# Threshold search of an expert-choice router: the candidate held as a lower part and a rise

### Which function is being tuned?

```python
k = n_tok // E                      # 4096 // 8 = 512
xf = x.reshape(n_tok, h)
logits = xf @ Wr + br
Sm = jax.nn.softmax(logits, axis=-1)
G_t, idx_t = jax.lax.top_k(Sm.T, k)
G = G_t.T
idx = idx_t.T
tokens = xf[idx]
...
y = jnp.zeros_like(xf).at[idx].add(G[..., None] * out)
```

### What does the change do?

The candidate is no longer a single number but a lower part, kept in turn in two columns of `low`, and a `rise`. The comparison joins both per partition (by maximum in the exponent phase, by addition in the mantissa phase) and compares the result with the data in one scalar_tensor_tensor, with the lower part broadcast over the 256 columns. The next lower part, and in the exponent phase the value that a successful test would give, are computed between the comparison and the wait for TensorE's sum. After the sum one instruction, the test, writes the new rise. Between the two phases, and ahead of the first one, the setup differs by some small instructions.

```diff
--- before.py
+++ after.py
@@ -1562,7 +1562,8 @@
         probT = sb("probT", [P, 2 * P])
         ge = sb("ge", [P, 2 * P], BF16)
         count = sb("count", [P, 1], BF16)
-        thr = sb("thr", [P, 1])
+        low = sb("low", [P, 2])
+        rise = sb("rise", [P, 1])
         base = sb("base", [P, 1])
         cand = sb("cand", [P, 1])
         kept = sb("kept", [P, 1])
@@ -1685,34 +1686,46 @@
             link(nc.vector.reciprocal(top[:, :], top[:, :]))
             nc.vector.tensor_tensor(logit[:, :, :], logit[:, :, :], top[:, :].unsqueeze(2).broadcast_to([P, TILES, EXPERTS]), ALU.mult).then_inc(prob_ready, 1)
 
-            link(nc.vector.memset(thr[:, :], 2.0 ** -126))
-            link(nc.vector.tensor_scalar(cand[:, :], thr[:, :], 2.0 ** EXP_STEPS[0], None, ALU.mult))
+
+
+            at = lambda k: low[:, k % 2:k % 2 + 1]
+            link(nc.vector.memset(at(0), 2.0 ** (EXP_STEPS[0] - 126)))
+            link(nc.vector.memset(rise[:, :], 0.0))
             dve.wait_ge(prob_turned, 1)
             link(nc.vector.tensor_copy(probT[:, :], psC[:, 0:2 * P]))
 
-            def at_or_above(k):
-                nc.vector.tensor_scalar(ge[:, :], probT[:, :], cand[:, 0:1], None, ALU.is_ge, ALU.add,
-                                        accum_out=count[:, 0:1]).then_inc(counted, 1)
+            def at_or_above(k, start, more, join):
+                nc.vector.scalar_tensor_tensor(ge[:, :], start.broadcast_to([P, 2 * P]), more, probT[:, :], join, ALU.is_le,
+                                               accum_out=count[:, 0:1]).then_inc(counted, 1)
+
+            def enough(k, step_, into):
                 dve.wait_ge(summed, k + 1)
-                link(nc.vector.scalar_tensor_tensor(kept[:, :], psC[:, 0:1], float(CAPACITY), cand[:, :], ALU.is_ge, ALU.mult))
+                link(nc.vector.scalar_tensor_tensor(into, psC[:, 0:1], float(CAPACITY), step_, ALU.is_ge, ALU.mult))
 
             with nc.allow_low_precision(reason="counts of at most 256 are exact in bfloat16"):
                 for k in range(len(EXP_STEPS)):
-                    at_or_above(k)
-                    if k + 1 < len(EXP_STEPS):
-                        link(nc.vector.tensor_scalar(cand[:, :], kept[:, :], thr[:, 0:1], 2.0 ** EXP_STEPS[k + 1], ALU.max, ALU.mult))
-                    link(nc.vector.tensor_tensor(thr[:, :], thr[:, :], kept[:, :], ALU.max))
-                link(nc.vector.tensor_scalar(base[:, :], thr[:, :], 0.5, None, ALU.mult))
+                    last = k + 1 == len(EXP_STEPS)
+                    at_or_above(k, at(k), rise[:, 0:1], ALU.max)
+                    up, down = (0, 1) if last else (EXP_STEPS[k + 1], EXP_STEPS[k + 1])
+                    link(nc.vector.tensor_scalar(cand[:, :], at(k), rise[:, 0:1], 2.0 ** up, ALU.max, ALU.mult))
+                    link(nc.vector.tensor_scalar(at(k + 1), at(k), rise[:, 0:1], 2.0 ** -down, ALU.max, ALU.mult))
+                    enough(k, cand[:, :], rise[:, :])
+                first = len(EXP_STEPS)
+                link(nc.vector.tensor_tensor(at(first + 1), at(first), rise[:, :], ALU.max))
+                link(nc.vector.tensor_scalar(base[:, :], at(first + 1), 0.5, None, ALU.mult))
                 link(nc.vector.tensor_scalar(steps[:, :], powers[:, :], base[:, 0:1], None, ALU.mult))
-                link(nc.vector.tensor_tensor(cand[:, :], thr[:, :], steps[:, 0:1], ALU.add))
+                link(nc.vector.tensor_copy(at(first), at(first + 1)))
+                link(nc.vector.tensor_copy(rise[:, :], steps[:, 0:1]))
                 for k in range(MANTISSA):
-                    at_or_above(len(EXP_STEPS) + k)
-                    if k + 1 < MANTISSA:
-                        link(nc.vector.scalar_tensor_tensor(cand[:, :], kept[:, :], thr[:, 0:1], steps[:, k + 1:k + 2], ALU.max, ALU.add))
-                    else:
-                        link(nc.vector.tensor_tensor(cand[:, :], kept[:, :], thr[:, :], ALU.max))
-                    link(nc.vector.tensor_tensor(thr[:, :], thr[:, :], kept[:, :], ALU.max))
-                at_or_above(ROUNDS - 1)
+                    n = first + k
+                    at_or_above(n, at(n), rise[:, 0:1], ALU.add)
+                    down = min(k + 1, MANTISSA - 1)
+                    link(nc.vector.scalar_tensor_tensor(at(n + 1), at(n), rise[:, 0:1], steps[:, down:down + 1], ALU.add, ALU.subtract))
+                    enough(n, steps[:, k:k + 1], rise[:, :])
+                n = ROUNDS - 1
+                at_or_above(n, at(n), rise[:, 0:1], ALU.add)
+                link(nc.vector.tensor_tensor(cand[:, :], at(n), rise[:, :], ALU.add))
+                enough(n, cand[:, :], kept[:, :])
             nc.vector.tensor_copy(thr_rep[:, :], kept[:, 0:1].broadcast_to([P, P])).then_inc(thr_ready, 1)
             dve.wait_ge(thr_turned, 1)
             wide = psC[:, 0:EXPERTS].unsqueeze(1).broadcast_to([P, TILES, EXPERTS])
```

### Where does the old version spend its time?

One profiled execution on the slowest core, in us unless ns is written; L12 is line 12 of the kernel. 1 busy time (PEld: TensorE's weight loads), 2 busy tenths in 40 slices (PEclk: granted clock), 3 DMA queues, 4 the chain that ended last, 5 costly groups with the idle time before them and its releaser, 6 DMA issues. The chain is left out here.

```text
span 3587.9 us, 109837 instructions
## 1 busy us (share of the span) xinstructions
PE 3200.2 (89%) x44034; PEld 1943.1 (54%) x44036; DVE 2503.4 (70%) x5307; ACT 2074.2 (58%) x3153; POOL 1105.7 (31%) x1378
## 2 busy tenths in 40 slices
PE   3695899999999999999999999999944978789978
PEld 1574555555655555655555655555523756444446
DVE  6412787888788788688878787878845128465567
ACT  2121487887588788578878767878821211344421
POOL 1522333333333333333333333333313335100015
PEclk7698999999999999999999999999976989899989
DMA  4333000000000000000000000000032340000001
GB/s 150 89 76 71 1 3 3 1 1 4 15 3 1 3 1 2 16 3 2 1 3 1 4 3 4 1 1 3 3 104 68 83 87 22 1 1 0 0 1 47
DMA packets 74529, 79.38 MB, mean 22 GB/s; under 512 B 14608, under 2 KB 69312, under 8 KB 74304
## 3 DMA queue, kind: packets, MB, share of 16 engines
q1 hardware_dynamic: 62080, 60.08, 5.4%
q0 software_dynamic: 12288, 17.05, 2.9%
HBM read 51.68 MB, written 29.62 MB: 23 GB/s over the span
## 5 line engine op out<-in xcount | busy, mean ns | idle before, releaser
L1055 PE MATMUL at_logits<-at_k_hi,at_q_hi 128*128 128x512 f16 x2048 | 781.5, 382 | 28.9 <-issue 15.9
L933 ACT ACTIVATE at_p_full<-at_logits,at_nmax,at_iscale 128x1024 f32<-128x1024 f32 x512 | 617.8, 1207 | 301.2 <-DVE at_nmax L669 296.1
L1055 PE MATMUL at_logits<-at_k_lo,at_q_hi 128*128 128x512 f16 x2048 | 776.9, 379 | 0.0
L1055 PE MATMUL at_logits<-at_k_hi,at_q_lo 128*128 128x512 f16 x2048 | 776.7, 379 | 0.0
L874 POOL TENSOR_TENSOR at_q_lo<-at_q_full,at_q_hi 128x256 f16<-128x256 f32 x512 | 344.4, 673 | 1160.0 <-DVE at_q_hi L658 1155.7
L682 DVE SCALAR_TENSOR_TENSOR at_p_lo<-at_p_full,at_rsum,at_p_hi 128x1024 f16<-128x1024 f32 x512 | 657.0, 1283 | 8.5 <-ACT at_p_hi L939 6.8
L939 ACT ACTIVATE at_p_hi<-at_p_full,at_rsum 128x1024 f16<-128x1024 f32 x512 | 597.7, 1167 | 11.8 <-DVE at_rsum L677 11.8
L943 ACT COPY at_a<-at_mixed 128x512 f32 (+1 forms) x1024 | 544.5, 586 | 13.6 <-PE at_mixed L1071 13.6
L664 DVE TENSOR_REDUCE at_top<-at_logits 128x1 f32<-128x512 f32 x512 | 353.2, 690 | 210.3 <-PE at_logits L1055 176.0
L1067 PEld LDWEIGHTS at_mixed<-at_wp_hi,at_p_hi 64*128 64x128 f16 x8192 | 357.6, 95 | 235.5 <-ACT at_a L943 184.7
L1067 PE MATMUL at_mixed<-at_wp_hi,at_p_hi 64*128 64x64 f16 x8192 | 418.0, 191 | 14.9 <-ACT at_a L943 11.6
(11 more groups left out here) (269 smaller groups left out, 4419.8 us busy)
## 6 DMA issues: line engine op xcount, KB each, us to landing
moe_x_wdown<-in_W_down SPq DMA_DIRECT2D x16, 640.0 KB
rows_scratch<-moe_r_rows SPq DMA_DIRECT2D x2, 4224.0 KB, 15.0
moe_x_wup<-in_W_up SPq DMA_DIRECT2D x8, 682.0 KB, 5.1
moe_r_x<-in_x SPq DMA_DIRECT2D x8, 512.0 KB, 9.5
at_x<-x_scratch SPq DMA_DIRECT2D x4, 1024.0 KB, 5.4
x_scratch<-at_x SPq DMA_DIRECT2D x32, 128.0 KB, 1.7
moe_r_x<-x_scratch SPq DMA_DIRECT2D x8, 512.0 KB, 9.0
last_x_residual<-x_scratch SPq DMA_DIRECT2D x8, 512.0 KB, 8.9
```

The lines of the kernel that those rows point to most:

```text
L933: nc.scalar.activation(p_full[:, slot % 2, :], psL[:, slot % 2, :], ACT.Exp, bias=nmax[:, slot:slot + 1], scale=iscale[:, 0:1], accum_out= ...
L1055: last = nc.tensor.matmul(psL[:, slot % 2, keys], left[:, slot, c, :], right[:, c, keys], start=k == 0, stop=k == 5)
```

### What were the times without the change?

| what | value |
|---|---|
| time, median of 3 | 3587.18 us (3587.16 to 3590.49) |
| the profiled execution, own time | 3589.68 us |
| the profiled execution, span | 3587.9 us |
| busy in the span: TensorE, VectorE, ScalarE, GpSimd | 89%, 70%, 58%, 31% |
| comparisons L1694 in the whole kernel | 62, 479 ns each |
| accumulator reads L1694 | 62, 85 ns each |
| VectorE idle before L1697, for TensorE's sum L1819 | 17.5 us in 62 times |
| first comparison of the first search starts | 51.82 us |
| two comparisons of the mantissa phase start | 63.56 and 64.97 us |
| last test L1697 of the first search starts | 95.36 us |
| write of the routed rows to DRAM, from issue to landing | 14.3 us (first), 15.7 us (second) |
| granted TensorE clock, 51.30 to 95.00 us | 0.50 |

### What was expected?

The prediction took a serial VectorE-TensorE loop as the bound; per search 9.9 us (mantissa) plus 1.3 (exponent) less 0.4 (between phases) gave 10.8, both searches 21.6, hence 3565.6 us, range 3560 to 3573.

### What happened to the run time?

Change in run time: -0.6%.

The changed kernel takes 3566.97 us (median of 4, 3565.44 to 3567.58) against 3587.47 us before (median of 4, 3587.16 to 3590.49): 20.5 us less. The ratio is 0.994, with a 95% interval from 0.9923 to 0.9958. The profiled execution spans 3565.8 us.

The account below looks back on a forecast made before the run.

Parts of the forecast that it names:

- what bounds the searches: Both searches: a serial loop between VectorE and TensorE sets their length; saving 10.8 us in one search, 21.6 us in both.
- the comparison costs hardly more in its new form: Comparison as scalar_tensor_tensor over 256 elements with broadcast operand: estimated 485 ns, as now (0.48 us).
- The danger named for the other side: Comparison with accumulation costs twice its 0.48 us: 30 us added against 21.6 saved, ending at 3595.6 us; chance of slower 0.04.
- the mantissa term: Mantissa rounds of each search: a round falls from 1.41 to 0.98 us, saving 9.9 us over 23 rounds.
- The rival: Follow-up forecast, mantissa rounds: update between comparison and test holds VectorE or its memory; round stays 1.05 us; no chance given.
- the reason why the update fits: Mantissa round: lower part's update (0.22 us plus 0.04 gap) fits VectorE's 0.28 us idle after the accumulator read almost exactly.
- the exponent rounds: Exponent phase: two updates and gaps, 0.50 us, against 0.28 idle; round takes 1.19 us, six rounds save 1.3 us.
- The step between the phases: Between exponent and mantissa phases: two more small instructions cost 0.4 us.
- the seventh round: Last exponent round of a search: saves nothing.

### Why was the prediction right, and where it was off?

**Main cause.** The kernel got 20.5 us faster (3587.47 to 3566.97 us, ratio 0.994, interval 0.9923 to 0.9958) because each round of the serial loop between VectorE and TensorE got shorter: the two threshold searches fell from 87.1 to 67.6 us, 19.4 us of the 20.5. In a mantissa round (1.41 us before) one of two small updates is gone and the other has moved into the time in which VectorE waits for TensorE's sum. With that update put back behind the sum, and a single wait ahead of the test, a round took 1.225 us, so the instruction that is gone is worth 0.19 us. With the update in the wait, and still a single wait ahead of the test, a round took 0.967 us, so the overlap is worth 0.26 us. The change as it was made gives 0.08 us of this back and runs at 1.05 us.

**Right: what bounds the searches.** The prediction held that nothing but the loop of VectorE and TensorE sets the length of the two searches. What was saved on VectorE's timeline, 19.4 us, appeared at the end, where 20.5 us were measured and 21.6 forecast (3565.6 us forecast, 3566.97 measured).

**Right: the comparison costs hardly more in its new form.** The comparison became a scalar_tensor_tensor with a broadcast operand. It was put at 485 ns from a broadcast operation of 424 ns and 60 ns for an operand read per partition, and 485 ns were measured, against 479 before. The danger named for the other side, that this form with an accumulation costs twice as much, did not appear. The sum put the accumulation at nothing without a row for it, and the agreement bears that out; no run took the two terms apart.

**Off: the size of the mantissa term.** The prediction took 0.98 us for a mantissa round and 9.9 us saved per search. The round took 1.05 us and the 23 rounds saved 23 x 0.364 = 8.4 us. The failing step is that the wait for TensorE's sum would end in the same 0.77 us after the comparison, whatever else the test has to wait for. The test has two waits now, and the one for the sum became an instruction of its own ahead of it, as its records in the trace show; from the modelled end of the matmul to the test it takes 0.12 us instead of 0.04. Exchanging the two waits, with the same work in the same order, made the wait for the update the separate one and brought the round to 0.97 us; leaving only one wait gave 0.97 us too; and adding a second wait that was long fulfilled to the kernel before lengthened its round from 1.41 to 1.48 us and its searches by 4.6 us (the whole kernel by 6.8). The rival, that the update itself delays the test, is thereby ruled out.

The Trainium skill, Perfetto Trace Analysis, section Per-engine timelines, describes such a difference: an instruction of VectorE is decoded and pushed into a wait queue before its semaphore is ready, while an instruction that the sequencer handles alone waits in the sequencer, which fetches and decodes the next one only afterwards. By that description a late wait in an instruction of its own puts the decoding of the test behind the event, and the three runs agree with it (0.07 to 0.08 us). The Trainium skill, Advanced Engine Details and Errata, section Network/Comms, gives 50 to 100 ns for a sequencer's reading of a semaphore; the measured 70 to 80 ns lie within, but no run here shows that it is this reading that takes the time.

**Off: the reason why the update fits.** The prediction let the update of the lower part start when the comparison's accumulator read had ended, 0.49 us into the round, so that it would fill the idle 0.28 us almost exactly. In the trace it starts together with that read, 0.41 us in, and ends at 0.63, ahead of the matmul's modelled end at 0.74. So it had room to spare.

**Off the other way: the exponent rounds.** For the same reason the two updates there end earlier than was assumed. A round took 1.10 us instead of the forecast 1.19, and the six rounds saved 1.9 us per search (with the first, which took 1.48 us before and 1.11 after) instead of 1.3. The step between the phases, with the seventh round, grew from 1.81 to 2.13 us, 0.3 us where 0.4 was taken. Two errors nearly cancel there: one instruction more runs between the phases, not two (0.19 us), and the seventh round's test, taken as unchanged, starts 0.90 instead of 0.77 us in, behind its two updates.

**The sum.** In the first search, 1.9 - 0.3 + 8.4 - 0.1 (the separate wait ahead of the last test) = 9.9 us, as measured (43.54 to 33.65), against the forecast 10.8. In the second search one mantissa round took 1.40 us instead of 1.05, so only 9.5 us were saved. It is the 25th round in both profiles of the changed kernel, and why it is long was not tested. So the searches saved 2.2 us less than forecast, and that the time came within 1.4 us of the forecast is in part luck: errors of both signs stand in the sum, and the whole kernel gained 1.1 us more than its searches did, in stretches that the change does not touch and that scatter by 3 to 4 us from one execution to another.

### What carries over to other kernels?

In a serial loop between two engines, look for work that does not depend on the other engine's answer and place it between the request and the wait: here an update of 0.22 us vanished from each round, while behind the wait it cost 0.26 us. When an instruction that follows a hand-over needs two waits, count the wait instructions as well as the work. In these kernels the instruction carried the wait that was written first, and the one written last became an instruction of its own: so write the wait for the late event first, or rearrange buffers so that one wait is enough. A saving computed per round should be checked against the round in the trace, since at 46 rounds an error of 0.08 us is 3.7 us.

### What did the runs show of the hardware?

- A second wait that was long fulfilled made VectorE's test start 0.07 us later in each of 62 rounds: the wait for the late event had become a separate instruction, whose record ends 0.05 us ahead of the test. With the late event waited for by the test itself and the early one by the separate instruction, nothing was lost (0.77 us from comparison to test, as with a single wait).
- A small VectorE instruction with no wait ahead of it started in the same 0.01 us as the accumulator read that ends the comparison before it (both at 62.68), not behind it.
- Single rounds were long in the kernels with separate waits, and at a fixed place of the program where it was profiled twice. The 25th round of the second search took 1.40 us instead of 1.05 in both profiles of the changed kernel and 1.28 instead of 0.97 in both with the waits exchanged; in the kernel before with the fulfilled wait it was the eighth round of the first search, 1.69 instead of 1.48, and there the instruction behind the test was late. In the kernel before and in the two with a single wait ahead of the test no round was long. In the changed kernel's long round the matmul and the separate wait run on time, and the test starts 0.58 us after VectorE's last work instead of 0.23:

```profile
2687.61 0.48 DVE L1698 SCALAR_TENSOR_TENSOR moe_r_ge<-moe_r_low,moe_r_rise,moe_r_probT 128x256 bf16<-128x256 f32 x1
...
2688.16 0.18 PE L1832 MATMUL moe_r_psC<-moe_r_count,moe_r_same_bf 128*128 128x1 bf16 x1 [0.86 <-DVE moe_r_ge L1698]
2688.82 0.16 DVE L1703 SCALAR_TENSOR_TENSOR moe_r_rise<-moe_r_psC,moe_r_steps 128x1 f32<-128x1 f32 x1 [0.58 <-PE moe_r_psC L1832]
```

What delays it there was not tested. The trace gives a suspect: in all five long rounds a transfer of 8192 bytes on the queue for instructions starts 0.66 to 0.81 us after the late instruction, early in the next round. Such transfers also stand in searches without a long round (two in the second search of the kernel before), so that the loading of instructions is not shown as the cause.
